# Adding the output bias to the residual in eight pieces inside the attention steps

## What was changed

GpSimd's one instruction over all 16 blocks of `h` is replaced by eight over two blocks each. Piece k is issued at the end of step k + 1, behind all that GpSimd does for that step. VectorE's first use of the biased `h`, in the last step, waits for all eight.

```diff
-            pool.wait_ge(hn_ready, 4)
-            pool.wait_ge(in_b, 16 * 2)
-            pool.tensor_tensor(h[:], h[:], bias_o[:].unsqueeze(1).broadcast_to([P, NT, D]),
-                               ALU.add).then_inc(h_biased, 1)
-            pool.wait_ge(h_biased, 1)
+            def bias_h(k):
+
+                if k == 0:
+                    pool.wait_ge(hn_ready, 4)
+                    pool.wait_ge(in_b, 16 * 2)
+                pool.tensor_tensor(h[:, 2 * k:2 * k + 2, :], h[:, 2 * k:2 * k + 2, :],
+                                   bias_o[:].unsqueeze(1).broadcast_to([P, 2, D]), ALU.add).then_inc(h_biased, 1)
+
...
-            over_steps(step)
+            for n in range(STEPS):
+                step(Step(0, n), has_ctx=n > 0, has_split=0 < n <= STEPS - BG, has_next=n < STEPS - 1)
+                if 1 <= n <= NT // 2:
+                    bias_h(n - 1)
...
-                            dve.wait_ge(h_biased, 1)
+                            dve.wait_ge(h_biased, NT // 2)
```

## The program it belongs to

```python
h = jnp.take(W, x, axis=0)                       # 2 x 1024 tokens, 256 wide
q, k, v = split(layernorm(h) @ Wqkv.T + Wqkv_b)  # 16 heads of 16
context = q
for _ in range(3):                               # three rounds, causal mask
    context = attention(context, k, v, mask)
h = h + context @ out_w.T + out_b
h = h + ffn(layernorm(h))                        # sum over 8 experts, linear in between
```

## The kernel as it stood

| quantity | value |
|---|---|
| median of 3 runs | 897.83 us (897.49 to 899.68) |
| profiled execution, its own time | 894.88 us |
| span in the trace | 893.1 us |
| TensorE busy | 832.3 us (93%) |
| VectorE busy | 717.1 us (80%) |
| ScalarE busy | 566.8 us (63%) |
| GpSimd busy | 248.5 us (28%) |

### Its profile

How to read it: one execution, slowest core, us unless ns; L and a number is a source line. 1 busy time by engine, 2 the same in 40 slices (tenths; PEclk the granted TensorE clock), 3 DMA queues, 4 the chain that set the end, 5 groups by cost and what they waited for, 6 DMA issues and landing times.

```text
span 893.1 us, 17209 instructions
## 1 busy us (share of the span) xinstructions
PE 832.3 (93%) x6146; PEld 434.4 (49%) x6146; DVE 717.1 (80%) x1335; ACT 566.8 (63%) x1152; POOL 248.5 (28%) x460
## 2 busy tenths in 40 slices
PE   3986876999999999999999999999999999999978
PEld 2753565754444444444444444444444444444446
DVE  1289303568999999999999999999999998899346
ACT  3154521147787777877777777787777777677731
POOL 6324210011333332333323233332331222312110
PEclk8899998999999999999999999999999999999989
DMA  8285899424675556765576655667545674450012
GB/s 276 92 279 132 228 194 215 151 30 69 96 114 86 84 85 91 112 90 84 86 100 99 96 84 85 97 96 106 83 82 83 99 104 69 80 83 3 14 36 82
DMA packets 54332, 93.22 MB, mean 104 GB/s; under 512 B 13268, under 2 KB 39144, under 8 KB 51944
## 3 DMA queue, kind: packets, MB, share of 16 engines
q1 hardware_dynamic: 47592, 73.26, 48.9%
q0 software_dynamic: 4032, 14.68, 6.0%
q10 hardware_dynamic: 2624, 4.19, 1.4%
HBM read 70.53 MB, written 18.87 MB: 100 GB/s over the span
## 4 chain that ended last, share of the span: by engine, by line
PE 83%; DMA 5%; ACT 4%; DVE 4%; issue 2%; SPq 1%; POOL 0%; ACTq 0%; DVEq 0%; POOLq 0%
PE ps L1043 23%; PE ps L1028 22%; PE ps L1012 21%; PE ps L950 6%; PE ps L1015 5%; PE ps L1079 3%; DMA work<-in_L_ffn_w 2%; DMA qst<-mrow 1%; PE ps L935 1%; DVE qst L751 1%; ACT work L671 1%; ACT qst L622 1%; DVE hn L728 1%; PE ps L1052 1%; PE ps L992 1%
## 5 line engine op out<-in xcount | busy, mean ns | idle before, releaser
L803 DVE TENSOR_REDUCE mx<-ps 128x1 f32<-128x512 f32 (+3 forms) x912 | 536.3, 650 | 49.1 <-PE ps L1015 29.7
L671 ACT ACTIVATE work<-ps 128x512 f32<-128x512 f32 (+1 forms) x960 | 478.2, 556 | 150.1 <-PE ps L1028 133.1
L1012 PE MATMUL ps<-kst,qst 96*128 96x512 bf16 (+3 forms) x1152 | 320.0, 327 | 0.0
L1028 PE MATMUL ps<-qst,kst 99*128 99x512 bf16 (+3 forms) x1152 | 305.7, 327 | 6.5 <-DMA qst<-mrow 3.1
L1043 PE MATMUL ps<-work,vst 128*32 128x512 f32 (+3 forms) x2304 | 220.8, 493 | 0.7 <-POOL work L568 0.7
L568 POOL TENSOR_SCALAR_AFFINE_SELECT work<-work 128x512 f32<-128x512 f32 x192 | 124.2, 647 | 247.1 <-ACT work L671 245.1
L1028 PEld LDWEIGHTS ps<-qst,kst 99*128 99x128 bf16 x1152 | 99.6, 97 | 131.6 <-ACT work L671 51.8
L1012 PEld LDWEIGHTS ps<-kst,qst 96*128 96x128 bf16 x1152 | 112.5, 98 | 90.1 <-DVE mx L803 38.6
L1015 PE MATMUL ps<-mask_r,mask_l 128*128 128x128 bf16 x768 | 147.0, 220 | 0.0
L1043 PEld LDWEIGHTS ps<-work,vst 128*32 128x32 f32 x2304 | 57.6, 109 | 103.9 <-ACT work L671 48.8
L1015 PEld LDWEIGHTS ps<-mask_r,mask_l 128*128 128x128 bf16 x768 | 75.5, 98 | 31.2 <-issue 0.3
(11 more groups left out here) (88 smaller groups left out, 464.0 us busy)
## 6 DMA issues: line engine op xcount, KB each, us to landing
qst<-q_parts SPq DMA_DIRECT2D x144, 128.0 KB, 6.7
kst<-k_parts SPq DMA_DIRECT2D x144, 128.0 KB, 7.1
work<-in_L_ffn_w POOLq DMA_DIRECT2D x12, 1024.0 KB, 12.3
vst<-v_ones SPq DMA_DIRECT2D x24, 512.0 KB, 10.9
q_parts<-qT SPq DMA_DIRECT2D x64, 96.0 KB, 2.0
work<-in_L_ffn_w ACTq DMA_DIRECT2D x4, 1024.0 KB, 8.6
v_ones<-vt SPq DMA_DIRECT2D x16, 256.0 KB, 3.7
q_parts<-qst SPq DMA_DIRECT2D x16, 192.0 KB, 2.8
```

The source lines that it names most:

```text
L671: act.activation(dst, src, ACT.Exp).then_inc(key_used, 1)
L803: dve.tensor_reduce(mx[:, heads[0]:heads[-1] + 1, i, half], src, AX.X, ALU.max).then_inc(nat_used, 1)
L1012: last = pe.matmul(o, qst[0:KS, s.u, q0:q0 + P], kst[0:KS, s.u, S * a + k0:S * a + k0 + w], start=True, stop=not diag)
L1028: last = pe.matmul(ps[:, ST_BANK + unit % ST_RING, x_h * w:(x_h + 1) * w], kst[0:KM, s.u, S * a + P * j:S * a + P * (j + 1)], qst[0:KM, s. ...
```

## On the chip

Run time went down by 1.1%.

The changed kernel takes 887.85 us (median of 4 runs, 886.97 to 890.43) against 897.72 us before (4 runs, 897.49 to 899.68): 0.989 of the time, 95% interval 0.9864 to 0.9916, so 7.5 to 12.2 us less. The profiled execution took 886.97 us with a span of 885.2 us; before it was 894.88 us with 893.1 us. VectorE's busy time fell from 717.1 to 709.1 us, with the same 1335 instructions, and GpSimd's hardly moved.

A forecast was written before the change was run, and what follows sets the result against it. The prediction took the chain of waits through VectorE's held subtraction in the projections as the bound. Its terms, 897.8 - 8.4 + 0.5, gave 889.9 us, likeliest 889.8, range 887.0 to 893.5.

The forecast's parts named there:

- The hold: Projections: GpSimd's add holds a VectorE subtraction for 9.05 us instead of 0.68; taking it out should remove 8.4 us.
- Eight pieces cost 0 to 2 us: Steps 1 to 8: pieces of 128x512, 1.15 us each, hold VectorE little; 0 to 2 us for all eight.
- Row maxima were not held: Steps: VectorE's row maxima out of PSUM run beside GpSimd unhindered; of 912 none took over 0.694 us.
- warning about short SBUF operations: Steps: the pieces may hit VectorE's short SBUF operations, included in the 0 to 2 us for all eight.
- Half a microsecond lost on balance beside the hold: The +0.5 us in the predicted total, added after the 8.4 us removed from the projections.
- DMA transfers that had used the pause to drain: Projections: a little of the gain may come back from transfers that drained during TensorE's idle time; no size given.
- that clock: Behind the projections' pause: granted clock was 0.84, so a little more may be won; no time given.
- The sum: Whole kernel: 897.8 - 8.4 + 0.5 = 889.9 us, likeliest 889.8, range 887.0 to 893.5.

## Review

### Why the prediction was right

The main cause: GpSimd's add of the output bias over all of the residual `h` held one VectorE subtraction for 9.05 us instead of 0.69 us in the projections, and the whole pipeline waited for it. Taken away from there, these 8.36 us are gone from the critical path, whether the add is cut into the steps (887.85 us), moved in one piece to the expert phase (888.42 us) or left out (887.42 us), against 897 to 898 us before. From that subtraction's start to GpSimd's memset behind the projections it was 29.6 us, and it is 20.7 to 21.6 us in the four kernels that have no add there.

- **The hold, forecast at 8.4 us.** Right: the two traces differ by 8.36 us at that instruction. That it is VectorE being held, and not merely a busy GpSimd, was shown by cutting the add into eight pieces at its old place: VectorE's subtractions then took up to 1.76 us each, one for each piece, and the kernel took 892.27 us, about half the gain. The Trainium skill, SBUF — State Buffer, section "Who interferes with whom", says that a VectorE instruction with two SBUF inputs contends with a GpSimd instruction that reads SBUF; its section "Summary: rules for kernel authors" adds that the one that issues second is blocked until the first has finished. The traces agree: the subtraction ended 0.54 us behind the add, and cut pieces and subtractions took turns at 1.68 us a pair.
- **Eight pieces cost 0 to 2 us.** Right: from the experts' last addition to the end the trace with the pieces has 704.36 us, and the four traces with no add in the steps have 703.65 to 704.07 us, so 0.3 to 0.7 us. A piece takes 1.27 us and not the 1.15 us forecast, and the next mask came 0.12 us late where 0.1 was forecast. Row maxima were not held, as forecast: none took over 0.695 us, and with the whole add moved beside the experts five of them took 2.94 us together, as before. The Trainium skill, SBUF — State Buffer, section "Who interferes with whom", states that such a reduction never contends on this chip, which the traces bear out. The forecast's warning about short SBUF operations did not come into play with the pieces: of 48 multiplications of two SBUF tiles none took over 0.47 us. It holds for the whole add: with that in step 1, one such multiplication took 7.46 us, and the kernel took 895.72 us.
- **Half a microsecond lost on balance beside the hold.** This term of the sum, for the pieces and for what comes back or is won on the way, is the step that missed, by size and, as far as two traces tell, by sign: they have -0.13 us in its place (+0.38 with the pieces, +0.07 up to the memset, +0.89 and -1.47 as follows). The forecast thought of DMA transfers that had used the pause to drain; the last transfer ahead of the memset took 3.65 us where it took 3.54 us, so that was 0.1 us. What came back was 0.89 us of restart: during the pause TensorE had finished its earlier products, so the next ones had begun 3.54 us behind the subtraction; now the chain of waits runs through those earlier products, and the next begin after 4.43 us. What was won besides was larger: after 8.25 us of idle time TensorE ran its next eight products at a mean granted clock of 0.71, in 5.16 us; without the idle time it stays at 1.00 and they take 3.69 us, 1.47 us less. The forecast named that clock and left it without a number.
- **The sum.** 889.8 us forecast (887.0 to 893.5), 887.85 measured. With the terms as traced, -8.36 + 0.89 - 1.47 + 0.07 up to the projections' end and +0.38 behind the experts come to -8.5 us; the medians differ by 9.87 us, with an interval of 7.5 to 12.2, and by 9.1 us with the 19 further runs of the kernel before (896.97 us). The rest, 1.4 or 0.6 us, is not assigned: the start-up ahead of the change alone varies by 2.9 us from trace to trace (21.97 to 24.91 us to TensorE's second group of expert transposes).

### What to carry to other kernels

A VectorE instruction that suddenly takes many times its usual time, and ends just behind a GpSimd instruction, as here 9.05 us instead of 0.69 us, is waiting and not working: its busy time in the profile hides the wait, and what stands behind it pays. Before cutting GpSimd's work, look at what VectorE does beside it: against reductions out of PSUM even 8.8 us in one piece cost nothing here, while an operation on two SBUF tiles waited until the GpSimd instruction ended: about 1.1 us for a piece, 7.0 and 8.4 us for the whole add. Where the place can't be chosen, cut the work so that a piece fits the gap up to GpSimd's next duty.

### What the runs showed of the hardware

That the hold works both ways was not expected: when the add was cut but left beside VectorE's subtractions, the pieces themselves took 1.71 us, where in the steps they take 1.27 us. And a hold of the same kind is still in the changed kernel, from a GpSimd instruction that reads nothing: two memsets beside VectorE's normalisation (line 734), which takes 7.99 us for four instructions where the same four take 1.38 us at 77.42 us. By VectorE's timeline of the changed kernel, then GpSimd's, and then the chain of waits:

```profile
46.44 7.99 DVE L734 TENSOR_SCALAR hn<-h,mv,rstd 128x256 f32<-128x256 f32 x4
```

```profile
46.83 7.13 POOL L525 MEMSET kst<- 3x4096 bf16 x2
```

```profile
46.44 7.99 DVE hn L734 x4
```

The Trainium skill, SBUF — State Buffer, section "Who interferes with whom", names this operation of VectorE among those that can enter a mode with both port pairs and can then contend with GpSimd. The trace agrees in that the two are slow side by side, and the difference of 6.6 us lies on the chain of waits; whether VectorE was in that mode, no run here shows. Moving the memsets wasn't tried, and the kernel before has the same stretch.
